# Last expert layer of a ViT/MoE/Mamba tower: results scattered with addition into a table of h in DRAM

## Chip, cores and metric

One core of a Trainium2 chip. The time is the device time of the whole kernel in microseconds (us), from one launch. Engines: TensorE (PE; its weight load is PEld), VectorE (DVE), ScalarE (ACT), GpSimd (POOL), SyncE (SP). SP issues DMAs through the hardware queue, POOL issues the indirect ones through the software queue; both feed the same 16 DMA engines.

## The reference

64 images of 37 tokens, 256 wide, go through a patch embedding, attention, a top-1 mixture of 8 experts, a Mamba-2 block with a gated unit and a layernorm, and at last a top-2 mixture of 8 experts. Only this last layer is touched:

```python
# h: (64, 37, 256); x = layernorm(h) as xt: (2368, 256)
logits = silu(xt @ rw1 + rb1) @ rw2 + rb2
_, idx = top_k(logits, 2)
w = softmax over the two chosen logits            # (n, 8), two non-zero
eo = silu(xt @ we1[e] + be1[e]) @ we2[e] + be2[e] # for each expert e
y = xt + sum_e w[n, e] * eo[n, e]
out = h + y
```

## The kernel before

All 2368 tokens are held as rows of 22 tiles of 111 tokens (`TT` = 111 partitions, `NT` = 22, `NTOK` = 2442 with the padding) in the SBUF tensor `h`. The program is a row of blocks (one per stage), with a barrier of all engines after each, so an engine that has nothing to do in a stage is idle in it.

The last layer has three stages.

**Routing** (`route_top2`, line 901). DVE normalises a tile (line 282, four buffers `ln.xn`), adds it to `h` (line 942), and SP stores it as 111 rows of 1 KB to the DRAM table `x_rows` (line 931, through `rows_of`, line 1588). A buffer is written again only when its store has landed (line 948). PE and ACT compute the router's logits. At the end DVE writes the two softmax weights of every token into `self.scores[0]` and `self.scores[1]`, each [111, 22] (lines 967 and 968).

**Placing** (`Sparse.place`, line 1600). DVE and PE rank the 4736 pairs of token and choice by expert and make blocks of 128 slots, each of one expert: `self.expert` (expert of each of the 44 blocks), `self.source` (token of each slot, the row gathered from `x_rows`) and `self.target` (row of the table `y_rows` that the slot's result goes to: token + choice * 2442, or a spare row of its own for an empty slot; lines 1722 to 1733). SP, POOL and ACT have nothing to do in it. A token's two experts differ, so the 128 rows of one block are all different.

**Experts** (`Sparse.experts`, line 1735), 44 blocks in a software pipeline (`run`, line 44; a number beside a function is its lag in blocks). For block b:

- POOL, in one stream: gather of block b (line 1813, indirect DMA of 128 rows into `xb`, two buffers, free when block b-2 was turned), then the scatter of block b-4 (line 1822, indirect DMA of 128 rows of 1 KB from `yb` into `y_rows`, when `keep_y` is done).
- SP: the expert's weights W1, W2 and biases, only when the expert changes (lines 1847 to 1868).
- PE: `turn` (line 1901), `up` of the block before (line 1914, 32 matmuls), `down` of the block before that (line 1927, 24 matmuls of 256 columns over high and low parts).
- ACT: copy of the turned block (line 1938), SiLU in 8 pieces (line 1950), the high part of hid (line 1956) and of W2 (line 1962).
- DVE: `rest_of_hid` (line 1980), `rest_of_w2` (line 1985), `keep_y` (line 1974: psum + bias2 into `yb`, two buffers; it waits for the store of block b-2).

When all scatters have landed (lines 1871 and 1872), SP reads `y_rows` back into `yg`, both choices of every token, three tiles at a time and each in two cuts of 96 and 15 partitions (`CUTS`, line 1877). DVE adds yg * score to `h` for three tiles in four, in one instruction for each choice (line 1998); POOL does the fourth with a multiplication and an addition (lines 1828 and 1833). SP stores the finished tiles of `h` to the output (lines 1887 and 1889).

The first expert layer (`choices` = 1) uses the same class; its sums stay in `h`.

```python
for b in range(NB + 4):
    if b < NB:
        reused(pool, turned, b, 2)
...
    if b >= 4:
        d = b - 4
        pool.wait_ge(kept2, d * SUB + SUB)
...
```

## Time and profile before

| what | value |
|---|---|
| median of 3 runs | 1583.36 us (1580.97 to 1584.52) |
| time of the profiled execution | 1579.21 us |
| its span, first to last instruction | 1577.4 us |
| mean granted TensorE clock | 0.911 |
| busy PE, PEld, DVE, ACT, POOL | 83%, 74%, 59%, 50%, 29% |

Times inside the trace are us from the start of the span. "Idle before" is time for which an engine waited ahead of such instructions, and the name behind the arrow is what ended the wait. A DMA's packets are its pieces on the DMA engines; "to landing" is from the start of the issuing instruction until the data's semaphore. The stages of the last layer are, in this trace: routing from 1144.6, placing from 1188.9, experts from 1223.9, and from 1541.6, when the last matmul is over, the sums and the output.

### The profile page before, as it was taken

How to read it: one execution, taken by the hardware profiler on the slowest of the kernel's cores; microseconds unless marked ns; L12 is line 12 of the kernel's file. 1: busy time of each engine (PE TensorE's matmuls, PEld its weight loads, DVE VectorE, ACT ScalarE, POOL GpSimd, SP SyncE). 2: the span in 40 equal slices, each digit the busy share in tenths (PEclk: the TensorE clock that was granted, in tenths of full speed). 3: DMA queues.
4: the chain of work that ended last, by engine and by line, in shares of the span. 5: the costliest groups of instructions: out<-in, count | busy, mean ns of one | idle time of the engine just before them, and what ended most of it. 6: DMA issues, size and time to landing. Idle time of an engine off the chain costs nothing. (4 is left out here: it accounts for less than half of the span.)

```text
span 1577.4 us, 30672 instructions
## 1 busy us (share of the span) xinstructions
PE 1309.2 (83%) x10198; PEld 1165.7 (74%) x10198; DVE 925.5 (59%) x1428; ACT 789.3 (50%) x1580; POOL 463.4 (29%) x547
## 2 busy tenths in 40 slices
PE   8899999999994399994648988888681699999990
PEld 6698888888883399994536666665481699999980
DVE  3636666656573455555556668676557255555555
ACT  1334444444441277882644544543250577887770
POOL 2400111111111122222255477575410222222224
PEclk9999999999997699997579999999985899999995
DMA  8300000000002345423000000000010512241226
GB/s 255 96 2 1 7 8 10 7 7 7 8 10 68 130 148 163 136 93 75 21 0 0 1 1 1 1 1 0 1 64 1 198 61 72 97 153 37 91 90 192
DMA packets 44673, 91.21 MB, mean 58 GB/s; under 512 B 10780, under 2 KB 31033, under 8 KB 39976
## 3 DMA queue, kind: packets, MB, share of 16 engines
q1 hardware_dynamic: 36008, 67.50, 13.4%
q0 software_dynamic: 6720, 18.36, 3.6%
q10 hardware_dynamic: 1856, 4.19, 0.7%
q8 instruction: 53, 0.87, 0.2%
q14 instruction: 36, 0.29, 0.1%
HBM read 189.51 MB, written 16.60 MB: 131 GB/s over the span
## 5 line engine op out<-in xcount | busy, mean ns | idle before, releaser
L1914 PE MATMUL ffn_ps<-ffn_xbT,ffn_w 128*128 128x128 f32 x2240 | 266.5, 278 | 2.2 <-DMA ffn_bias<-in_b 2.2
L1914 PEld LDWEIGHTS ffn_ps<-ffn_xbT,ffn_w 128*128 128x128 f32 x2240 | 260.5, 195 | 2.9 <-issue 2.7
L1980 DVE TENSOR_TENSOR ffn_hid_low<-ffn_hid,ffn_hid_high 128x1024 fp32r<-128x1024 f32 x70 | 85.8, 1226 | 206.7 <-ACT ffn_hid_high L1956 206.7
L1950 ACT ACTIVATE ffn_hid<-ffn_ps,ffn_bias 128x128 f32<-128x128 f32 x560 | 159.7, 369 | 93.8 <-PE ffn_ps L1914 93.8
L1985 DVE TENSOR_TENSOR ffn_w_low<-ffn_w,ffn_w_high 128x2048 fp32r<-128x2048 f32 x70 | 160.5, 2292 | 38.0 <-ACT ffn_w_high L1962 38.0
L1927 PE MATMUL ffn_ps<-ffn_w_high,ffn_hid_high 128*128 128x256 f32 x560 | 167.1, 298 | 13.4 <-issue 6.7
L1822 POOL DMA_INDIRECT ffn_y_rows<-ffn_yb,ffn_target x70 | 69.3, 990 | 346.0 <-DVE ffn_yb L1974 346.0
L1927 PE MATMUL ffn_ps<-ffn_w_low,ffn_hid_high 128*128 128x256 f32 x560 | 161.0, 288 | 0.0
L1927 PE MATMUL ffn_ps<-ffn_w_high,ffn_hid_low 128*128 128x256 f32 x560 | 160.9, 287 | 0.0
L1962 ACT ACTIVATE ffn_w_high<-ffn_w 128x2048 fp32r<-128x2048 f32 x70 | 133.2, 1902 | 0.0
L1927 PEld LDWEIGHTS ffn_ps<-ffn_w_high,ffn_hid_high 128*128 128x128 f32 x560 | 109.4, 195 | 19.4 <-issue 19.2
L1813 POOL DMA_INDIRECT ffn_xb<-ffn_x_rows,ffn_source x70 | 68.3, 976 | 150.3 <-POOLq L96 111.3
L1927 PEld LDWEIGHTS ffn_ps<-ffn_w_high,ffn_hid_low 128*128 128x128 f32 x560 | 110.0, 196 | 0.0
L1927 PEld LDWEIGHTS ffn_ps<-ffn_w_low,ffn_hid_high 128*128 128x128 f32 x560 | 109.9, 196 | 0.0
L569 POOL TENSOR_SCALAR attn_ra<-attn_mv 111x1 f32<-111x1 f32 x22 | 4.2, 192 | 324.2 <-DVE attn_mv L832 324.2
L736 ACT ACTIVATE pT<-psT 111x444 f32<-111x444 f32 x88 | 47.5, 540 | 81.8 <-PE psT L655 81.4
L789 DVE TENSOR_REDUCE top<-psS 111x8 f32<-111x888 f32 x44 | 47.6, 1083 | 67.4 <-PE psS L644 67.4
L725 ACT ACTIVATE qk<-psP 128x444 f32<-128x444 f32 x88 | 47.7, 542 | 63.8 <-PE psP L602 63.6
L1956 ACT ACTIVATE ffn_hid_high<-ffn_hid 128x1024 fp32r<-128x1024 f32 x70 | 74.1, 1059 | 2.2
L1258 POOL TENSOR_TENSOR m_R_high<-upto,dA_high 111x888 fp32r<-111x888 f32 x22 | 42.3, 1922 | 94.3 <-PE psSeg L1381 94.3
L1938 ACT ACTIVATE ffn_xbT<-ffn_psX 128x256 f32<-128x256 f32 x70 | 25.4, 363 | 87.6 <-PE ffn_psX L1901 87.6
L412 PE MATMUL psE<-tok_wT,patches 128*111 128x256 f32 x264 | 62.7, 390 | 7.9 <-DMA tok_wT<-in_tok_WT 4.8
(261 smaller groups left out, 3369.6 us busy)
## 6 DMA issues: line engine op xcount, KB each, us to landing
ffn_w<-in_W SPq DMA_DIRECT2D x140, 1024.0 KB
ffn_bias<-in_b SPq DMA_DIRECT2D x70, 128.0 KB
patches<-in_patchesT SPq DMA_DIRECT2D x22, 333.0 KB
ffn_yg<-ffn_y_rows SPq DMA_DIRECT2D x21, 288.0 KB, 4.0
ffn_x_rows<-attn_xr SPq DMA_DIRECT2D x22, 111.0 KB
ffn_x_rows<-ln_xn SPq DMA_DIRECT2D x22, 111.0 KB
out<-h SPq DMA_DIRECT2D x7, 288.0 KB
ffn_xb<-ffn_x_rows,ffn_source POOLq DMA_INDIRECT x70, 2.9
```

What stands on the lines that cost most here:

```text
L412: mm = nc.tensor.matmul(psE[0:TT, k % 2, 0:D], patches[:, k, kc, :], wT[:, kc, :], start=kc == 0, stop=kc == KP - 1)
L725: nc.scalar.activation(qk[:, (k // 2) % 2, 2 * n:2 * n + 2, :], psP[:, qk_unit(t, n) % 2, 0:4 * TT].rearrange("p (c t) -> p c t", c=2), AC ...
L789: nc.vector.tensor_reduce(tv.rearrange("q (p j) -> q p j", p=2), src, AX.X, ALU.max)\
L1813: pool.indirect_dma_start(xb[:, b % 2, j, :], None, self.x_rows, bass.IndirectOffsetOnAxis(ap=self.source[:, at:at + 1], axis=0))\
L1822: pool.indirect_dma_start(self.y_rows, bass.IndirectOffsetOnAxis(ap=self.target[:, at:at + 1], axis=0), yb[:, d % 2, j, :], None).then_inc ...
L1914: mm = nc.tensor.matmul(ps1[:, (s * NU + u) % 4, q * BLOCK:(q + 1) * BLOCK], w1[:, s, kc, f * 128:(f + 1) * 128], xbT[:, s, kc, :], start= ...
L1927: mm = nc.tensor.matmul(ps2[:, (s * SUB + j) % 2, 0:D], x[:, s, f, j * 128:(j + 1) * 128], w[:, s, f, :], start=f + m == 0, stop=f == KF - ...
L1950: ins = nc.scalar.activation(hid[:, f, :], ps1[:, (s * NU + u) % 4, q * BLOCK:(q + 1) * BLOCK], ACT.Silu, bias=bias1[:, s, f:f + 1])
L1956: nc.scalar.activation(hidh[:, s, :, :], hid[:, :, :], ACT.Copy).then_inc(hid_high, 1)
L1962: nc.scalar.activation(w2h[:, s, :, :], w2[:, s, :, :], ACT.Copy).then_inc(w2_high, 1)
L1980: nc.vector.tensor_tensor(hidl[:, k % 2, :, :], hid[:, :, :], hidh[:, k % 2, :, :].bitcast(F32), ALU.subtract).then_inc(hid_low, 1)
L1985: nc.vector.tensor_tensor(w2l[:, k % 2, :, :], w2[:, k % 2, :, :], w2h[:, k % 2, :, :].bitcast(F32), ALU.subtract).then_inc(w2_low, 1)
```

## The change

For the layer with two choices (`self.adding`):

- `x_rows` gets rows of 258 numbers (1032 bytes): 256 of the token and its two scores. The stores of routing fill the first 256. The scores lie in one tensor `score_pairs` [111, 22, 2], which SP stores in the placing stage in one DMA: 2442 pieces of 8 bytes. The gather brings 258 numbers per slot.
- `y_rows` now has one row per token (and the spare rows). SP fills it in the placing stage with `h` (16 DMAs, 2.5 MB). A slot's target is its token, whichever choice; `self.second` says which choice it is.
- On DVE, `pick_score` (two instructions on one column, at lag 0) makes each slot's score from the two gathered, and `keep_y` gets one more instruction that multiplies the block's 128x256 result by it.
- The scatter has `compute_op=ALU.add`: the DMA adds to the row in DRAM. Since two blocks can hit the same row, each scatter waits for the landing of the one before; the first waits for the filling of `y_rows`, and the first gather for the scores. Gathers from block 2 on also wait for `pick_score` of two blocks earlier.
- After the last scatter has landed, one DMA from DRAM to DRAM copies 2368 rows to the output. The reading back, the sums on DVE and POOL and the stores of `h` are gone in this layer.

In the first expert layer nothing moves but some names.

```diff
-        self.x_rows = nc.dram_tensor(name + "_x_rows", (NTOK, D), F32, kind="Internal").ap()
-
-        self.y_rows = nc.dram_tensor(name + "_y_rows", (choices * NTOK + self.groups * 128, D), F32,
-                                     kind="Internal").ap()
+        self.x_rows = nc.dram_tensor(name + "_x_rows", (NTOK, D + (2 if choices == 2 else 0)), F32, kind="Internal").ap()
+
+        self.adding = choices == 2
+        self.y_rows = nc.dram_tensor(name + "_y_rows", (NTOK + self.groups * 128, D), F32, kind="Internal").ap()
+        if self.adding:
+            self.h_rows_in = g["sem"](name + "_h_rows_in")
+            self.scores_in = g["sem"](name + "_scores_in")
         self.g = g
 
     def rows_of(self, i):
 
-        return self.x_rows[i * TT:(i + 1) * TT, :] if isinstance(i, int) else self.x_rows[bass.ds(i * TT, TT), :]
+        return (self.x_rows[i * TT:(i + 1) * TT, 0:D] if isinstance(i, int)
+                else self.x_rows[bass.ds(i * TT, TT), 0:D])
 
     def allocate(self, c):
         sb, n = self.g["sb"], self.name
+        if self.adding:
+            self.second = sb(n + "_of_second", [128, self.groups], c=c)
+            self.score_pairs = sb(n + "_score_pairs", [128, NT, 2], c=c)
...
+        if self.adding:
+            self.scores = [self.score_pairs[:, :, j] for j in range(2)]
+        else:
+            self.scores = [sb(f"{n}_score{j}", [128, NT], c=c) for j in range(self.choices)]
...
+            if self.adding:
+                @block.sync
+                def _(sp):
+                    h = self.g["h"]
+                    with_scores = self.x_rows.rearrange("(i p) d -> p i d", p=TT)[:, :, D:D + 2]
+                    sp.dma_start(with_scores, self.score_pairs[0:TT, :, :]).then_inc(self.scores_in, 16)
+                    for lo in range(0, NT, 3):
+                        hi = min(lo + 3, NT)
+                        rows = self.y_rows[lo * TT:hi * TT, :].rearrange("(n p) d -> p n d", p=TT)
+                        for p, q in CUTS:
+                            sp.dma_start(rows[p:q], h[p:q, lo:hi, :]).then_inc(self.h_rows_in, 16)
...
                 link(nc.vector.tensor_scalar(empty[:], token[:], 0.0, None, ALU.is_lt))
+                if C == 2:
+                    link(nc.vector.tensor_scalar(self.second[:], token[:], float(NTOK), None, ALU.is_ge))
+                    link(nc.vector.scalar_tensor_tensor(out=token[:], in0=self.second[:], scalar=-float(NTOK),
+                                                        in1=token[:], op0=ALU.mult, op1=ALU.add))
                 link(nc.vector.tensor_tensor(empty[:], empty[:], spare, ALU.mult))
                 link(nc.vector.tensor_tensor(empty[:], empty[:], token[:], ALU.add))
                 link(nc.vector.tensor_copy(self.target[:], empty[:]))
-                if C == 2:
-                    link(nc.vector.tensor_scalar(second[:], token[:], float(NTOK), None, ALU.is_ge))
-                    link(nc.vector.scalar_tensor_tensor(out=token[:], in0=second[:], scalar=-float(NTOK),
-                                                        in1=token[:], op0=ALU.mult, op1=ALU.add))
...
-            xb = sb(n + "xb", [128, 2, SUB, D], c=c)
+            xb = sb(n + "xb", [128, 2, SUB, D + (2 if self.adding else 0)], c=c)
+            slot_score = sb(n + "slot_score", [128, 2, NB], c=c)
+            score_gap = sem(n + "score_gap", c)
+            score_picked = sem(n + "score_picked", c)
...
-            yg = sb(n + "yg", [128, C, NT, D], c=c)
+            yg = None if self.adding else sb(n + "yg", [128, C, NT, D], c=c)
...
                         reused(pool, turned, b, 2)
+                        if self.adding:
+                            if b == 0:
+                                pool.wait_ge(self.scores_in, 16)
+                            else:
+                                reused(pool, score_picked, b, 2)
                         for j in range(SUB):
                             at = b * SUB + j
                             pool.indirect_dma_start(
                                 xb[:, b % 2, j, :], None, self.x_rows,
                                 bass.IndirectOffsetOnAxis(ap=self.source[:, at:at + 1], axis=0))\
                                 .then_inc(xb_in[b % 2], 16)
-                    if b >= 4:
+                    if b >= 4 and self.adding:
+                        d = b - 4
+                        pool.wait_ge(y_scaled, d + 1)
+
+                        if d == 0:
+                            pool.wait_ge(self.h_rows_in, 16 * 2 * -(-NT // 3))
+                        else:
+                            pool.wait_ge(stored[(d - 1) % 2], ((d - 1) // 2 + 1) * 16)
+                        pool.indirect_dma_start(
+                            self.y_rows, bass.IndirectOffsetOnAxis(ap=self.target[:, d:d + 1], axis=0),
+                            yb[:, d % 2, 0, :], None, compute_op=ALU.add).then_inc(stored[d % 2], 16)
+                    elif b >= 4:
...
+                if not self.adding:
+                    for _ in sum_tiles(pool, shares[1], add):
+                        pass
...
+                if self.adding:
+                    flat = out.rearrange("b t d -> (b t) d")
+                    sp.dma_start(flat, self.y_rows[0:IMAGES * TOK, :]).then_inc(h_stored, 16)
+                    sp.wait_ge(h_stored, 16)
+                    return
                 for n, (lo, hi) in enumerate(parts):
-                    for j in range(C):
-                        rows = self.y_rows[j * NTOK + lo * TT:j * NTOK + hi * TT, :].rearrange("(n p) d -> p n d", p=TT)
-                        for p, q in CUTS:
-                            sp.dma_start(yg[p:q, j, lo:hi, :], rows[p:q]).then_inc(fetched[n], 16)
-                for j in range(C):
-                    at = j * NTOK + whole * TT
-                    sp.dma_start(yg[0:rest, j, whole, :], self.y_rows[at:at + rest, :]).then_inc(fetched[-1], 16)
-                if out is not None:
-                    flat = out.rearrange("b t d -> (b t) d")
-                    for lo, hi in parts:
-                        wait_summed(sp, hi)
-                        rows = flat[lo * TT:hi * TT, :].rearrange("(n p) d -> p n d", p=TT)
-                        for p, q in CUTS:
-                            sp.dma_start(rows[p:q], h[p:q, lo:hi, :]).then_inc(h_stored, 16)
-                    wait_summed(sp, NT)
-                    sp.dma_start(flat[whole * TT:, :], h[0:rest, whole, :]).then_inc(h_stored, 16)
-                    sp.wait_ge(h_stored, 16 * (2 * len(parts) + 1))
+                    rows = self.y_rows[lo * TT:hi * TT, :].rearrange("(n p) d -> p n d", p=TT)
+                    for p, q in CUTS:
+                        sp.dma_start(yg[p:q, 0, lo:hi, :], rows[p:q]).then_inc(fetched[n], 16)
+                sp.dma_start(yg[0:rest, 0, whole, :], self.y_rows[whole * TT:whole * TT + rest, :])\
+                    .then_inc(fetched[-1], 16)
...
+                    if self.adding:
+                        at = slice(b, b + 1) if isinstance(b, int) else bass.ds(b, 1)
+                        dve.wait_ge(score_picked, b + 1)
+                        dve.wait_ge(kept2, b + 1)
+                        nc.vector.tensor_scalar(yb[:, s, 0, :], yb[:, s, 0, :], slot_score[:, 1, at], None,
+                                                ALU.mult).then_inc(y_scaled, 1)
+
+                def pick_score(b, k):
+                    if not self.adding:
+                        return
+                    s = k % 2
+                    at = slice(b, b + 1) if isinstance(b, int) else bass.ds(b, 1)
+                    dve.wait_ge(xb_in[s], since(b, k, 16 * SUB))
+                    first, second = xb[:, s, 0, D:D + 1], xb[:, s, 0, D + 1:D + 2]
+                    nc.vector.tensor_tensor(slot_score[:, 0, at], second, first, ALU.subtract)\
+                        .then_inc(score_gap, 1)
+                    dve.wait_ge(score_gap, b + 1)
+                    nc.vector.scalar_tensor_tensor(out=slot_score[:, 1, at], in0=slot_score[:, 0, at],
+                                                   scalar=self.second[:, at], in1=first,
+                                                   op0=ALU.mult, op1=ALU.add).then_inc(score_picked, 1)
...
-                run(dve, NB, 2, [(1, rest_of_hid), (1, rest_of_w2), (2, keep_y)])
+                run(dve, NB, 2, [(0, pick_score), (1, rest_of_hid), (1, rest_of_w2), (2, keep_y)])
+                if self.adding:
+                    return
...
-        return (np.arange(groups)[None] * 128 + np.arange(128)[:, None] + choices * NTOK + 1).astype(np.float32)
+        return (np.arange(groups)[None] * 128 + np.arange(128)[:, None] + NTOK + 1).astype(np.float32)
```

## Rows read from the trace of the kernel before

**Rows 1.** Busy time by stage: us, busy us (instructions) per engine, clock, DMA share, GB/s.
```profile
1144.60:1188.90 44.30, 35.40 (x308) 34.64 (x308) 26.68 (x103) 21.06 (x68) 4.69 (x4) 0.85 0.17 57
1188.90:1223.90 35.00, 6.28 (x68) 5.80 (x68) 26.74 (x48) 0.00 (x0) 0.00 (x0) 0.50 0.00 0
1223.90:1541.60 317.70, 303.81 (x2552) 299.16 (x2552) 169.15 (x131) 239.81 (x485) 85.44 (x87) 0.97 0.29 99
1541.60:1577.40 35.80, 0.00 (x0) 0.00 (x0) 22.54 (x35) 0.00 (x0) 16.41 (x21) 0.55 0.73 207
```

**Rows 2.** Chain of waits, 1500 to 1578: start us, us, what.
```profile
1520.34 0.22 PE ffn_psX L1901 x2
...
1541.73 0.43 DVE ffn_yb L1974
...
1542.43 2.38 DMA ffn_y_rows<-ffn_yb,ffn_target
...
1544.88 0.35 SPq L1877
...
1548.40 4.43 DMA ffn_yg<-ffn_y_rows
```

**Rows 3.** Timeline of the last 36 us: start us, us, engine, line.
```profile
1549.91 22.82 DVE L1998 SCALAR_TENSOR_TENSOR h<-ffn_yg,ffn_score,h 111x256 f32<-111x256 f32 x34 [7.76 <-DMA ffn_yg<-ffn_y_rows]
...
1572.78 0.24 SPq L1889 DMA_DIRECT2D out<-h  x1
```

**Rows 4.** Waits of SP from 1540: us in total, times, longest.
```profile
SPq L1746 <- DMA out<-h: 3.3, 1, 3.3
```

**Rows 5.** Line 282, 1144 to 1182: duration min/median/max ns; then idle time before it, times.
```profile
L282 DVE TENSOR_SCALAR ln_xn<-h,ln_mv,ln_rstd x22: 406/412/414, 1146.4 to 1178.1; 111x256 f32 x12, 111x256 f32<-111x256 f32 x10
...
  DMA ffn_x_rows<-ln_xn: 6.6, 10
```

**Rows 6.** DMA issues, whole run: count, KB each, median us to landing.
```profile
ffn_yg<-ffn_y_rows SPq DMA_DIRECT2D x21, 288.0 KB, 4.0
...
ffn_xb<-ffn_x_rows,ffn_source POOLq DMA_INDIRECT x70, 2.9
...
ffn_y_rows<-ffn_yb,ffn_target POOLq DMA_INDIRECT x70, 2.4
```

**Rows 7.** DMA queue from 1547 to 1557: packets, MB, share of 16 engines.
```profile
q1 hardware_dynamic: 2953, 2.77, 101.7%
```

**Rows 8.** DMA traffic from 1225 to 1240.
```profile
DMA packets 1245, 5.00 MB, mean 333 GB/s; under 512 B 445, under 2 KB 573, under 8 KB 732
```

**Rows 9.** DMA queue from 1170 to 1178.
```profile
q1 hardware_dynamic: 580, 0.58, 20.4%
```

**Rows 10.** Timeline, placing and the start of the experts.
```profile
1193.50 0.17 DVE L1681 TENSOR_SCALAR ffn_count<-ffn_psRank 111x8 f32<-111x8 f32 x1 [2.83 <-PE ffn_psRank L1654]
...
1223.91 1.08 POOL L1813 DMA_INDIRECT ffn_xb<-ffn_x_rows,ffn_source  x1 [74.01 <-POOLq L96]
1224.05 0.39 SPq L1852 DMA_DIRECT2D ffn_w<-in_W  x1
```

**Rows 11.** DMA queue from 66 to 70, small tables.
```profile
q1 hardware_dynamic: 1469, 0.25, 32.9%
```

**Rows 12.** Groups on DVE, experts, 1250 to 1541: busy, mean ns, idle before, releaser.
```profile
L1980 DVE TENSOR_TENSOR ffn_hid_low<-ffn_hid,ffn_hid_high 128x1024 fp32r<-128x1024 f32 x42 | 51.5, 1226 | 103.2 <-ACT ffn_hid_high L1956 103.2
L1974 DVE TENSOR_TENSOR ffn_yb<-ffn_ps,ffn_bias 128x256 f32<-128x256 f32 x42 | 17.5, 417 | 0.0
```

**Rows 13.** Timeline of POOL in the experts.
```profile
1510.67 0.99 POOL L1822 DMA_INDIRECT ffn_y_rows<-ffn_yb,ffn_target  x1 [4.40 <-DVE ffn_yb L1974]
1511.96 0.97 POOL L1813 DMA_INDIRECT ffn_xb<-ffn_x_rows,ffn_source  x1 [0.30 <-issue]
1517.59 0.99 POOL L1822 DMA_INDIRECT ffn_y_rows<-ffn_yb,ffn_target  x1 [4.66 <-DVE ffn_yb L1974]
1524.26 0.99 POOL L1822 DMA_INDIRECT ffn_y_rows<-ffn_yb,ffn_target  x1 [5.68 <-DVE ffn_yb L1974]
```

12 lines of the change are left out of this document (4 added, 8 removed).

## The prediction, made before the changed kernel was run

> **What bounds the kernel now.** First the table by stage, for where an engine is saturated. In the experts' stage PE is busy 303.8 of 317.7 us; in routing the DMA share is 0.17; in placing SP, POOL and the DMA engines do nothing for 35.0 us (POOL x0, DMA share 0.00); and in the last 35.8 us PE does nothing [rows 1]. So an operation that the change puts beside the experts is free while PE's feed holds, one in placing is free while it ends within 35 us, and what it takes from the last stage is taken from the time. Next, the chain of waits, for what the last stage consists of: keep_y of the last block (to 1542.16), the scatter (issued 1542.43, 2.38 us to landing), SP's first read issued at 1544.88, the reads, the sums [rows 2]. The timeline shows 34 sums on DVE from 1549.91 to 1572.73 and the last store issued at 1572.78 [rows 3]; SP waits 3.3 us for it [rows 4] and the span ends at 1577.4, about 1.1 us later. DVE's sums, not the transfers, set this end.
>
> **The tail, removed and put in its place.** From the end of keep_y, 1542.16:
> - One more pass on DVE over 128x256: 0.41 us, the normalisation on 111x256 [rows 5], and 0.05 for its semaphore (SP follows the scatter's landing by 0.07 [rows 2]): 1542.62.
> - POOL starts 0.27 us after DVE, as now [rows 2]: 1542.89.
> - The scatter with addition. No such DMA is in the trace. A plain one lands in 2.4 us and a gather, which reads DRAM, in 2.9 [rows 6]. Below: 2.4, the addition costs nothing. Above: 5.3, a reading and a writing one after the other. A whole-queue cost under 2.4 is excluded, since a read is added and nothing removed. I take 3.5, nearer the plain scatter, as packets and POOL's work are the same and the eight rows of a DMA engine can overlap: 1546.39, and SP issues at 1546.45.
> - The copy of 2368 x 1024 B = 2.42 MB, DRAM to DRAM. A part without bandwidth: a read of 288 KB (0.295 MB) lands in 4.0 us [rows 6], of which 1.1 at 277 GB/s, leaves 2.9. The rate: the tail's reads fill all 16 engines with 1 KB packets and move 2.77 MB in 10 us, 277 GB/s [rows 7]: 8.75 us. Ends: 333 GB/s, that of the weights' window [rows 8], 7.3 us; half of 277, as one memory now reads and writes, 17.5 us. I take 277, since the packets of the row table are the same. Landed 11.65 us after issue: 1558.10.
> - The last 1.1 us stay: end at 1559.2 against 1577.4, **-18.2 us**.
>
> The Trainium skill ("DMA: Bandwidth & Descriptors", "Why a DMA increments its semaphore by 16 and not by 1") says that a DMA runs on the largest number of engines up to 16 that divides the slowest dimension of both sides. By it 2368 rows get all 16. The trace agrees for the stores of 111 rows, below.
>
> **Routing.** The 22 stores of normalised tiles keep their 111 packets of 1 KB, but rows of `x_rows` now start every 1032 bytes. This stage is held by these stores: between 1170 and 1178, 580 packets take 20.4% of 16 engines, so 3.3 engines, 45 ns a packet [rows 9]; DVE waits ten times for such a store before it may normalise [rows 5]. A tile is 37 packets on each of three engines, so one more nanosecond per packet is 22 x 37 = 814 ns. Ends: 0 (same bytes and count), and 10 ns, the distance to the tail's 55 ns (101.7% of 160 engine-us / 2953 packets [rows 7]), 8.1 us. I take 2 ns, near the end that changes nothing: **+1.6 us**. The Trainium skill ("DMA: Bandwidth & Descriptors", "How a descriptor splits into AXI transactions") has a descriptor that does not start on 256 bytes split into one transaction more; by it this term would be about one beat in 33, an estimate of 1 us.
>
> **Placing.** SP issues the scores' DMA at the start of the stage, about 1189.1, then 16 stores of h. Before, SP's next DMA is W1 at 1224.05, and POOL's first gather starts at 1223.91 [rows 10]: 35 us of cover. The h rows are 2.5 MB in about 153 packets per engine: at 45 ns 6.9 us, hidden. The scores are 2442 pieces of 8 bytes. Their side in SBUF has 111 partitions as its slowest dimension, like the stores of routing, so I put them on three engines too: 814 pieces each. All fits if a piece takes under (35 - 6.9) / 814 = 34.5 ns. No write of this kind is in the trace. Below: small reads, 32.9% of 64 engine-us over 1469 packets, 14 ns [rows 11], so 11.7 us. Above: two 1 KB packets, a reading and a writing of the memory's line, 90 ns, so 73 us. I take the small reads as nearest in bytes: **0**, covered by the idle queue; rival B is where that cover is gone. DVE's list of placing is the same in number; only reordered.
>
> **Experts, on DVE.** Per block two instructions on a column, 0.17 us each like the shortest of placing [rows 10], the multiplication 0.41, three waits of about 0.05: 0.9 us. DVE idles 103.2 / 42 = 2.46 us per block before `rest_of_hid`, for ACT [rows 12]; keep_y has no idle time before it, and all the new work comes between it and that wait. So 1.5 us stay: **0**. If cover were short, the high and low parts would be late and PE with them, 44 times. `pick_score` waits for a gather that landed long before: the last block's gather is issued at 1511.96 [rows 13] and, with 2.9 us, is there at 1514.9, while PE turns it at 1520.34 [rows 2].
>
> **Experts, on POOL.** Behind the scatter's new wait stands the gather of five blocks on, and behind it PE's `turn`. Scatters are issued at 1510.67, 1517.59, 1524.26: one per 6.8 us [rows 13]. A scatter is 0.46 later through DVE, and the one before it has landed after 3.5 us, or 5.3 at the upper end: under 6.8, no wait, and the gather's 5.4 us of lead becomes 4.9. POOL issues as much as before. **0**.
>
> **Sum.** -18.2 + 1.6 = -16.6. Against the profiled execution's own 1579.21 us that is 1562.6; the median of the three runs lies 4.2 above it, so I forecast 1583.4 - 16.6 = **1566.8 us**. Its own range: below, -1.1 (scatter) -1.5 (copy) -1.6 (routing) and 3 for the spread of runs, 1560; above, +1.8, +8.75, +6.5, near 1582 with not all at once.
>
> **Rivals.**
> - **B, the scores' pieces are slow (slower).** Place: the queue of three DMA engines at the start of the experts. W1 sits in the same queue and gather 0 waits for the scores. Price: 814 pieces at 90 ns and 6.9 us, minus 35: 45 us, so 1612. It decides against the change from (35 - 6.9 + 16.6) / 814 = 55 ns a piece; at 45 ns it costs 8.5. For it: nothing in the trace writes so little to DRAM, and three engines do the work of 16. Against it: small reads at 14 ns. Chance 0.11 above 55 ns. The Trainium skill ("DMA: Bandwidth & Descriptors", "Specifications") holds that below 512 bytes a DMA engine reads, modifies and writes. That speaks for this rival, and no row here shows it.
> - **C, additions do not fit in a block.** Each must land before the next; over 6.8 us POOL's chain replaces PE as the bound, at 43 x (L - 6.8). With L = 8 that is 51.6, and 4.5 more in the tail: 1623. It turns at L = 7.1, where both reach 16.6. Against it is 5.3 as the sum of both ways. 0.06.
> - **D, the copy runs on one engine.** Three engines move 72 GB/s (0.58 MB in 8 us [rows 9]), one 24: 101 us in place of 8.75, so 1659. 0.04.
> - **E, the gain is eaten** by a copy at half rate with routing at its upper end and a score piece near 40 ns: 1580 to 1587. 0.04.
> That the change does nothing is excluded: the sums leave the program, and a block's 128 targets are all different.
>
> **Chances.** Forecast 0.75; B, C and D 0.21; E 0.04. 0.2% is 3.2 us, about what can be told from no change here. Faster 0.75, same 0.04, slower 0.21. The range 1558 to 1590 holds the forecast with its unknown costs, E and the mild part of B; C, D and the rest of B are left out.
>
> **What would show it.** Right: after the last keep_y one multiplication of about 0.4 us, a scatter landing in 2.4 to 5.3 us, one copy of 10 to 13 us, no sums; idle time before `rest_of_hid` down to about 1.5 us, PE still over 95% busy in the experts; the first W1 and gather landing as now. Wrong: PE idle at the experts' start with the gather waiting for the scores (B), POOL's scatters spaced over 7 us (C), 24 GB/s in the last stage (D), tiles of routing over 1.7 us apart.

## The result and the profile after

The changed kernel takes 1577.09 us (median of eight runs, 1569.81 to 1579.33), against 1583.94 for the kernel before (eight runs, 1580.5 to 1586.7). The ratio is 0.9948, with a 95% interval of 0.9930 to 0.9966 (the two medians alone give 0.9957). So it is faster, by 6.9 us between the medians where 16.6 were forecast. The profiled execution took 1578.43 us with a span of 1576.6; it is the second slowest of the eight.

The busy time by stage of the kernel after, with the columns and stages of [rows 1]; the experts end at the last keep_y:

```profile
1147.12:1195.40 48.28, 36.95 (x308) 35.15 (x308) 26.41 (x103) 21.92 (x68) 4.68 (x4) 0.89 0.17 53
1195.40:1230.27 34.87, 6.28 (x68) 5.79 (x68) 26.74 (x48) 0.00 (x0) 0.00 (x0) 0.50 0.33 73
1230.27:1560.42 330.15, 310.37 (x2552) 304.93 (x2552) 199.40 (x263) 239.98 (x485) 137.94 (x87) 0.95 0.39 96
1560.42:1576.60 16.18, 0.00 (x0) 0.00 (x0) 0.78 (x2) 0.00 (x0) 1.55 (x1) 0.61 0.51 158
```

Placing costs nothing. The tail shrinks from 35.67 us (from the start of the last keep_y, 1541.73 in [rows 2], to 1577.4) to 16.18, so -19.5. Routing grows by 3.8 to 4.0 us, by where its end is put. The experts grow from 317.8 us to 330.15: 12.3 us that the prediction put at nothing. Upstream of routing the code is unchanged, but the stage starts 2.5 us later; over the kernels of this study that start lies between 1142.6 and 1150.8, so it is spread.

The last instructions, in the timeline of the kernel after:

```profile
1560.42 0.42 DVE L2010 TENSOR_TENSOR ffn_yb<-ffn_ps,ffn_bias 128x256 f32<-128x256 f32 x1 [4.89 <-PE ffn_ps L1963]
1560.96 0.35 DVE L2016 TENSOR_SCALAR ffn_yb<-ffn_yb,ffn_slot_score 128x256 f32<-128x256 f32 x1
1561.59 1.55 POOL L1856 DMA_INDIRECT ffn_y_rows<-ffn_yb,ffn_target  x1 [4.24 <-DVE ffn_yb L2016]
1565.37 0.65 SPq L1918 DMA_DIRECT2D out<-ffn_y_rows  x1
```

The scatter with addition lands 3.8 us after its start (3.5 forecast), although POOL needs 1.55 us to issue it, where a plain one took 0.99 [rows 13]. The copy runs at full width and lands in 10.2 us (11.65 forecast).

Where the experts' 12.3 us went is seen in PE's waits, 1235 to 1560 (engine line waited for: us in total, times, longest):

```profile
PE ffn_psX L1937 <- DMA ffn_xb<-ffn_x_rows,ffn_source: 11.0, 2, 9.4
PE ffn_ps L1950 <- DMA ffn_bias<-in_b: 6.5, 3, 2.2
```

The first line is the start of the stage and the same in both kernels (11.1 us before). The second is new. PE's first matmuls of a block (`up`) wait three times for the semaphore of W1 and its bias, each time at a change of expert. Before, W1 was there. The expert changes seven times, at blocks 2, 10, 17, 25, 26, 38 and 42 counted from zero; the waits are at 26, 38 and 42, and at the other four PE waits 0.11 us for W1 at most. The timeline around the last of the three, kernel after:

```profile
1524.90 1.59 POOL L1856 DMA_INDIRECT ffn_y_rows<-ffn_yb,ffn_target  x1 [3.10 <-DVE ffn_yb L2016]
1526.52 1.23 DVE L2036 TENSOR_TENSOR ffn_hid_low<-ffn_hid,ffn_hid_high 128x1024 fp32r<-128x1024 f32 x1 [1.43 <-ACT ffn_hid_high L1992]
1526.80 1.82 POOL L1844 DMA_INDIRECT ffn_xb<-ffn_x_rows,ffn_source  x1 [0.30 <-issue]
1527.14 3.74 PE L1950 MATMUL ffn_ps<-ffn_xbT,ffn_w 128*128 128x128 f32 x32
...
1528.45 0.34 SPq L1895 DMA_DIRECT2D ffn_w<-in_W  x1
...
1536.43 5.46 PE L1950 MATMUL ffn_ps<-ffn_xbT,ffn_w 128*128 128x128 f32 x32 [2.19 <-DMA ffn_bias<-in_b]
```

and the same change in the kernel before (its scatter and gather are the first two of [rows 13]):

```profile
1512.88 1.22 DVE L1980 TENSOR_TENSOR ffn_hid_low<-ffn_hid,ffn_hid_high 128x1024 fp32r<-128x1024 f32 x1 [2.49 <-ACT ffn_hid_high L1956]
...
1513.50 3.74 PE L1914 MATMUL ffn_ps<-ffn_xbT,ffn_w 128*128 128x128 f32 x32
...
1514.78 0.34 SPq L1852 DMA_DIRECT2D ffn_w<-in_W  x1
...
1520.40 3.74 PE L1914 MATMUL ffn_ps<-ffn_xbT,ffn_w 128*128 128x128 f32 x32
```

Count from the start of `up` of the block ahead of the change. Before, the gather is issued 1.54 us ahead of it and its issue has ended by -0.57; after, it is issued at -0.34 and ends at +1.48. W1 is issued at +1.28 before and +1.31 after. So the gather's rows have moved on top of W1's first microseconds. Before, W1 had 5.6 us from its issue (1514.78) to the `up` that needs it (1520.40), and with the collision they aren't enough. Each wait of 2.1 to 2.2 us costs 3.9 us, because the `up` behind it takes 5.46 us and not 3.74: after the idle time the granted clock over that stretch is 0.69 (a mix of its two levels, 1.2 and 2.4 GHz), while it is 1.00 in the same 32 matmuls ahead of the change. Three times 3.9 are 11.7 of the 12.3 us.

The gather's delay has three parts. Its start comes 1.20 us later against `up`: 0.6 us because the scatter ahead of it takes 1.59 us to issue and not 0.99, and 0.6 because VectorE's scaling stands ahead of that scatter. By then VectorE's next operation, `rest_of_hid` (hid_low in the rows), has already begun, 0.28 us ahead of the gather; before, it began 0.92 us behind the gather's start. That is the third part: the gather's issue takes 1.82 us and not 0.97. All 36 gathers of the kernel after that start while this operation runs take 1.26 to 1.85 us and end 0.86 to 0.87 us behind its end; all 37 of the kernel before in which it begins later take 0.97.

The DMA queues in 2 us behind W1's issue, from 0.6 us after its start (q0 is POOL's gathers and scatters, q1 SP's loads; packets, MB, share of 16 engines), first after, 1529.1 to 1531.1:

```profile
q0 software_dynamic: 30, 0.11, 74.4%
q1 hardware_dynamic: 4, 0.03, 9.5%
```

and before, 1515.4 to 1517.4, where the gather is through:

```profile
q1 hardware_dynamic: 49, 0.40, 67.2%
```

W1 has moved 0.03 MB in place of 0.40. The 30 packets of the gather hold the engines for 74.4% of 32 engine-us, 0.79 us each; ahead of W1 in the kernel before, from 1513.2 to 1515.2, they took 0.21 (48 packets, 32.0% of the same span).

### The profile page after: what moved, and what is told of

It reads as the page before. It is cut to its first block and busy times, and to the rows that moved or that the text cites. A ratio compares the mean times of both kernels' runs of the same rounds, so it can differ in the third digit from the quotient of the medians.

```text
span 1576.6 us, 30977 instructions
## 1 busy us (share of the span) xinstructions
PE 1318.7 (84%) x10198; PEld 1172.3 (74%) x10198; DVE 934.7 (59%) x1526; ACT 790.3 (50%) x1580; POOL 497.2 (32%) x527
## 5 line engine op out<-in xcount | busy, mean ns | idle before, releaser
L1950 PE MATMUL ffn_ps<-ffn_xbT,ffn_w 128*128 128x128 f32 x2240 | 272.4, 282 | 8.8 <-DMA ffn_bias<-in_b 8.7
L1950 PEld LDWEIGHTS ffn_ps<-ffn_xbT,ffn_w 128*128 128x128 f32 x2240 | 266.0, 198 | 10.1 <-issue 10.1
L1844 POOL DMA_INDIRECT ffn_xb<-ffn_x_rows,ffn_source x70 | 95.1, 1359 | 162.1 <-POOLq L96 115.3
L1258 POOL TENSOR_TENSOR m_R_high<-upto,dA_high 111x888 fp32r<-111x888 f32 x22 | 38.2, 1738 | 99.7 <-PE psSeg L1381 99.7
## 6 DMA issues: line engine op xcount, KB each, us to landing
out<-ffn_y_rows SPq DMA_DIRECT2D x1, 2368.0 KB, 10.2
```

Of the source, the lines that this page charges most:

```text
L1844: pool.indirect_dma_start(xb[:, b % 2, j, :], None, self.x_rows, bass.IndirectOffsetOnAxis(ap=self.source[:, at:at + 1], axis=0))\
L1950: mm = nc.tensor.matmul(ps1[:, (s * NU + u) % 4, q * BLOCK:(q + 1) * BLOCK], w1[:, s, kc, f * 128:(f + 1) * 128], xbT[:, s, kc, :], start= ...
```

## The experiments

The table holds all runs. Each ratio is to the kernel before as it was run beside that kernel, with medians of 1582.2 to 1584.2 us, so medians of different rows can differ by 1 or 2 us for that alone. Stages are those of each profiled execution: routing to the first counting matmul of placing (1.7 to 1.9 us further than in the stage tables), experts from the first gather to the last keep_y, the tail behind that; W1 is PE's waits for W1 in the experts, of 0.2 us or more. The experts' column holds spread that has nothing to do with W1: `up` of block 4 starts between 36.5 us (e9) and 40.5 us (e8) behind the first gather, ahead of any wait for W1, and from `up` of the last block to the last keep_y it is 13.5 us (e9) to 15.8.

```
                          median   ratio   95% interval   routing experts tail  W1 waits
before                     1583.9                         46.2   317.8   35.7   none
after                      1577.1  0.9948  0.9930-0.9966  50.0   330.2   16.2   3: 6.5
e1  no addition            1565.7  0.9889  0.9865-0.9912  50.1   317.8   14.8   1: 0.9
e13 no scale, no pick      1567.4  0.9896  0.9871-0.9921  50.2   320.0   15.1   1: 1.6
e3  W1 first               1574.5  0.9946  0.9925-0.9967  50.1   324.9   15.9   none
e5  before, W1 first       1586.7  1.0023  1.0004-1.0043  46.5   318.5   36.2   1: 0.2
e4  before, gather 0.6 late 1583.9  1.0001  0.9986-1.0017  46.3   320.4   36.2   1: 1.5
e8  before, gather 2.0 late 1594.5  1.0067  1.0047-1.0086  46.1   330.9   35.2   3: 6.0
e7  before, travel alone   1587.1  1.0032  1.0021-1.0043  50.1   317.0   37.8   none
e2  pitch 1280             1572.4  0.9931  0.9910-0.9952  46.5   324.9   16.2   3: 5.7
e9  gather first           1569.6  0.9926  0.9907-0.9944  50.1   318.9   17.5   4: 3.6
e10 e9, pitch 1088         1568.3  0.9916  0.9899-0.9934  48.8   325.0   15.4   4: 3.4
e11 e9, pitch 1280         1566.7  0.9894  0.9866-0.9923  46.4   325.5   18.8   4: 4.2
e12 e11, W1 first          1569.0  0.9911  0.9888-0.9935  46.5   323.2   15.5   2: 1.1
```

The waits fall on blocks 26, 38 and 42 counted from zero, and in e9, e10 and e11 also, with 0.2 to 0.3 us, on block 10 (one of the expectations counts from one).

### Which part of the change makes the gather late

```diff
# e1, the scatter in the experts
-                            yb[:, d % 2, 0, :], None, compute_op=ALU.add).then_inc(stored[d % 2], 16)
+                            yb[:, d % 2, 0, :], None).then_inc(stored[d % 2], 16)
```

> The changed kernel, with its 44 scatters writing instead of adding (so of a token's two results only the one written last stands in the table: the additions are left out). Everything else stays: the scale on VectorE, the gather of 1032-byte rows, the stores at that pitch. Theory T (the loss in the experts is three W1 loads at a change of expert that collide with a gather that comes too late, and the gather is late because POOL takes 1.59 us instead of 0.99 to issue a scatter with addition): POOL's scatter back at about 1.0 us, the gather issued 0.6 us earlier, and at most one or two of the three W1 waits of 2.2 us (each 4.0 us with the half clock behind it) go, so the time falls by 4 to 12 us against the changed kernel (ratio to before 0.987 to 0.992). Rival A (it is the traffic of the additions themselves, 144 packets in place of 48 and the reads of the table): all three waits go, experts back at 318 us, ratio about 0.987. Rival G (the gather itself, 1.65 us instead of 0.97 on POOL and VectorE's added scale ahead of the scatter, makes it late): nothing returns but the tail's own 1 us, ratio 0.994. The scatter's landing in the tail should be 2.4 instead of 3.7 us, and the routing of rows (+3.8 us) unchanged.

Without the addition the experts are back at 317.8 us. PE's waits and POOL's scatters in e1:

```profile
PE ffn_ps L1950 <- DMA ffn_bias<-in_b: 0.9, 1, 0.9
```

```profile
L1856 POOL DMA_INDIRECT ffn_y_rows<-ffn_yb,ffn_target x44 | 43.5, 989 | 204.0 <-DVE ffn_yb L2016 204.0
```

The kernel leaves the addition out, so its result is not that of the others. The time came out 11.4 us below the changed kernel's median (9.3 by the ratios), as theory T has it at its upper end. It doesn't separate T from rival A, as both expected it. Rival G is out: the gather, too, is back at 0.97 us.

The other half, VectorE's share taken away and the addition left; this kernel leaves the scores out of the result:

```diff
# e13
-                                reused(pool, score_picked, b, 2)
+                                pass
...
-                        pool.wait_ge(y_scaled, d + 1)
+                        pool.wait_ge(kept2, d + 1)
...
-                        dve.wait_ge(score_picked, b + 1)
-                        dve.wait_ge(kept2, b + 1)
-                        nc.vector.tensor_scalar(yb[:, s, 0, :], yb[:, s, 0, :], slot_score[:, 1, at], None,
-                                                ALU.mult).then_inc(y_scaled, 1)
...
-                run(dve, NB, 2, [(0, pick_score), (1, rest_of_hid), (1, rest_of_w2), (2, keep_y)])
+                run(dve, NB, 2, [(1, rest_of_hid), (1, rest_of_w2), (2, keep_y)])
```

> The changed kernel without VectorE's three added instructions of a block (the two that pick the score, the one that scales), and POOL waiting for the bias addition instead: the scores are left out of the result, the additions and the 1032-byte rows stay. It is the other half of the run without additions: there VectorE's part stayed and the three W1 waits went. POOL's scatter can start 0.7 us earlier, and the gather behind it too. Theory D (additions make POOL 0.6 us longer at the scatter, VectorE's part makes it 0.7 us later, and it is their sum, with the gather's own lengthening where VectorE's next subtraction begins inside it, that puts the gather on W1's start): the gather begins at about 1.0 us before the turn instead of 0.3, its issue shrinks or stays at 1.7 us, and the three waits for W1 shrink to one to two of up to 1.5 us; experts 318 to 324 us, ratio 0.987 to 0.991. Rival X (the additions alone do it, whatever VectorE adds): three waits of about 2 us, experts 328 to 330 us, ratio 0.993 to 0.995.

One wait of 1.6 us is left, experts 320.0 us. So theory D holds in the main: with the addition alone or VectorE's part alone the waits at blocks 38 and 42 are gone and 0.9 to 1.6 us are left at 26, and together they make the loss. In e1 and e13 the gather of these blocks starts 0.93 to 1.09 us ahead of `up`, still ahead of `rest_of_hid`, which begins 0.6 us ahead of `up`, and its issue stays at 0.97 to 0.99 us. With both it starts 0.35 us ahead of `up`, behind `rest_of_hid`, and the lengthening comes on top. That is the step in the price; the expectation has the order of the two the wrong way round, as the gather is longer when VectorE's operation has begun first.

### Is it enough that the gather is late

```diff
# e4 (512 columns) and e8 (1536 columns), kernel before
+                        if C == 2 and b >= 4:
+                            nc.gpsimd.memset(idle[:, :], 0.0).then_inc(held, 1)
+                            pool.wait_ge(held, b - 3)
...
```

> The kernel before, which computes the same, with one thing added: from the fifth block of the last layer's experts on, POOL clears a 128 x 512 tile that nobody reads, and waits for it, ahead of each gather. No addition, no longer rows, no scale. It makes every gather and every scatter behind it later by the memset's duration, which I put at 0.5 to 1.5 us. Theory T (a gather late by 1 to 2 us collides with W1): the three waits for W1 appear in the kernel before, 1 to 2.2 us each, with the half clock behind them, and the experts grow by 6 to 12 us, ratio 1.004 to 1.008. Rival A (only the additions' traffic slows W1): W1 waits stay at zero, experts 318 us, ratio 1.000. If the delay is under 0.7 us, T allows a ratio between 1.000 and 1.004, and the profile's W1 landing decides.

The memset took 0.55 us. One change of the three lost 1.5 us, the others nothing, and the time didn't move measurably. That alone proves little, so it was made longer.

> The kernel before, which computes the same, with the delay of the earlier run made three times as long: a 128 x 1536 tile is cleared ahead of each gather from the fifth block on, which I put at 1.65 us and 0.25 for the wait, so that the gather's issue ends about as late in the turn as in the changed kernel (2 us later than before). No addition, no scale, no longer rows. Theory L (it is enough that the gather is late: its transfers then lie on the start of W1's): PE waits for W1 at the changes at blocks 26, 38 and 42, 1 to 2.2 us each, the half clock behind them, experts 324 to 330 us, ratio 1.004 to 1.008. Rival A (lateness alone does little; the additions slow the gather's own packets, which took 0.9 us of an engine each at a change after, against 0.29 before): the gather's packets stay at about 0.3 us, W1 waits come to at most one or two of under 1 us, ratio 1.000 to 1.003.

This is the changed kernel's picture without one addition in it. POOL at the last change in e8:

```profile
1524.59 0.99 POOL L1827 DMA_INDIRECT ffn_y_rows<-ffn_yb,ffn_target  x1 [2.55 <-DVE ffn_yb L1979]
1525.58 1.40 POOL L1814 MEMSET ffn_idle<- 128x1536 f32 x1
1527.25 1.59 POOL L1818 DMA_INDIRECT ffn_xb<-ffn_x_rows,ffn_source  x1 [0.27 <-POOL ffn_idle L1814]
```

PE's waits in the experts:

```profile
PE ffn_ps L1919 <- DMA ffn_bias<-in_b: 6.0, 3, 2.3
```

and the queues in 2 us behind W1's issue, 1529.3 to 1531.3:

```profile
q0 software_dynamic: 22, 0.09, 55.9%
q1 hardware_dynamic: 1, 0.01, 2.7%
```

The same three waits, +13.1 us in the experts; some 2 of these stand ahead of block 4, whose gather is the first to be delayed, and the three waits with the lower clock behind two of them make 9.5. A late gather is enough for the loss. The end of its issue at this change, counted from the start of `up` (W1 is issued at +1.15 to +1.33), and the wait that follows, each from its timeline:

```
before -0.57  none     e13 -0.10  none     e4 -0.02  none     e1 +0.01  none
e9     -0.29  0.3      e8  +1.45  2.3      e2 +1.47  2.2      after +1.48  2.2
```

The gather's packets are slow here too (0.81 us each), and its issue is 1.59 us long, so neither is a property of the addition: rival A, that only the additions' traffic does it, is refuted. The additions and the longer rows aren't needed for the loss.

Lateness is not all, though. At the change at block 10 the gather is just as late, its issue ends at +1.45 to +1.47 in e8, e2 and the kernel after and W1 is issued at about +1.3, and PE waits 0, 0 and 0.11 us. At blocks 17 and 25 it ends 0.6 us behind W1's issue in all three, and there is no wait for W1. The queues in e8 at block 10, 1306.2 to 1308.2:

```profile
q1 hardware_dynamic: 44, 0.36, 59.7%
q0 software_dynamic: 48, 0.13, 28.2%
```

There the gather's packets take 0.19 us each and W1 moves 0.36 MB. What makes them slow at 38 and 42 and not at 10 is open.

Nor does a wait always cost more than itself. In e2 the wait at block 42 is as long, and the granted clock over the `up` behind it is 1.00:

```profile
1530.34 3.83 PE L1953 MATMUL ffn_ps<-ffn_xbT,ffn_w 128*128 128x128 f32 x32 [2.21 <-DMA ffn_bias<-in_b]
```

### Can it be moved

```diff
# e3, and e5 on the kernel before
-                run(sp, NB, 2, [(1, load2), (0, load1), (1, load_bias2)])
+                run(sp, NB, 2, [(0, load1), (1, load2), (1, load_bias2)])
```

> The changed kernel, with SP's order in a turn of the experts changed alone: the load of W1 ahead of the load of W2 (which waits for a later buffer). W1 can then be issued up to 1.9 us earlier at a change of expert, and nothing else is different. Theory T (three W1 loads late by 2.2 us, each 4.0 us with the half clock behind it): the waits of PE for W1 fall from three of 2.2 us to none above 0.5 us, `up` at blocks 27, 39 and 43 takes 3.7 instead of 5.46 us, the experts go from 330 to 318 us, and the time falls by 9 to 12 us against the changed kernel (ratio to before about 0.987 to 0.989). Rival (the W1 wait is bandwidth lost to the scatter's and gather's transfers, whenever W1 starts): the wait moves with the load and falls only in part; ratio 0.991 to 0.994. A second rival: W2 is then the late one, PE waits for it at `down` and the gain is gone; ratio 0.994 or above.

The ratio, 0.9946, is that of the changed kernel. PE's waits in e3:

```profile
PE ffn_ps L1963 <- DVE ffn_w_low L2041: 6.5, 4, 2.8
PE ffn_ps L1963 <- issue: 6.5, 4, 3.2
```

W1's waits are gone and W2's low half is late in their place: the second rival, in part (experts 324.9 us). In the kernel before these two rows are 3.3 us in one wait and 3.4 in one. The expectation of 318 us was wrong by 6.9. Is it the order alone?

> The kernel before with SP's order alone changed, as in the run of the changed kernel with W1 loaded first; it computes the same. That run took PE's waits for W1 away and put waits for W2's low half in their place, 6.5 us in all. Theory C (the weights of a change are late by the sum of what moves at the change, whichever load comes first, and in the kernel before that sum just fits): here no wait of PE for W1 appears, and those for W2 stay at 3.3 us as in the kernel before, ratio 0.999 to 1.001. Rival O (the order itself makes W2 late, with or without additions): PE's waits for W2's low half grow by 2 to 5 us, each with the half clock behind it, ratio 1.002 to 1.004, and the run with W1 first said nothing of the additions.

In the kernel before the order costs 0.7 us in the experts, which is within their spread, and the wait for W2's half is 2.7 us, where it was 3.3; so there all of a change fits but for 0.2 us, and theory C stands for the experts. The median is 0.2% above before, with an interval that starts at 1.0004; its profiled execution (1578.9) is the fastest of its twelve and doesn't show where, so that part is open.

```diff
# e9: the gather of block b + 1, which stood behind the scatter of block b - 4, now stands ahead of it
-                for b in range(NB + 4):
+                for b in range(NB + (5 if self.adding else 4)):
...
-                    if b >= 4 and self.adding:
-                        d = b - 4
+                    if b >= 5 and self.adding:
+                        d = b - 5
...
```

> The changed kernel, with POOL's order in a turn of the last experts swapped: the gather of a block ahead of the scatter with addition that stood before it. The additions, their 144 packets, the scale and the row length all stay. The gather can be issued from the moment the scores of its buffer are picked (2.3 us before the turn), 1.6 us earlier than now; the scatter comes 1.3 us later, which nothing but its yb buffer waits for. Theory T (the three W1 loads are slowed by the gather that was queued behind the addition): gather back to 0.97 us on POOL, its packets to 0.3 us, W1 waits at most one of under 1 us, experts at 318 to 321 us, ratio 0.986 to 0.990. Rival A (the additions' own packets, which now lie on W1's start, slow it): the three waits stay at 1.5 us or more each, ratio 0.993 to 0.997. The routing (+3.8 us) is unchanged, and the tail is longer by nothing or 0.3 us.

The experts take 318.9 us with all additions in them, though some 2 us of the gain are no more than a quick start of the stage, and 1.4 a quick end. The ratio, 0.9926, lies between the ranges of both theories, with an interval that overlaps the changed kernel's, and the tail is 1.3 us longer, where 0.3 was the most expected. The gather's issue is 0.99 us; now it is the scatter that can start behind `rest_of_hid`, and 32 of its issues take 1.59 to 2.59 us, most of them ending 1.46 to 1.48 us behind the end of that operation. PE's waits for W1 in e9:

```profile
PE ffn_ps L1950 <- DMA ffn_bias<-in_b: 3.6, 4, 2.7
```

At blocks 38 and 42, 0.3 us is left of 2.2, more than in e1, e4 and e13, whose gathers come later. At block 26, where the two loads of one change and W1 of the next follow each other without a gap, 2.7 us stay (with the lower clock behind it in e10 and e11, 5.46 and 6.76 us of `up`, and without it here, 3.83). So theory T is right for two changes. For the third something of A may be, as the additions' packets now lie on the loads; no run without the addition has this order, so that is not shown.

### The routing of rows

> The kernel before with the travel of the scores alone: the table of x at a pitch of 1032 bytes, a transfer of 2442 pieces of 8 bytes into its last two columns (of h's first two, which nobody reads) that the first gather waits for, and gathers of 1032 bytes. Scores are still applied at the end, scatters write to a table of two results per token as before, and the result is the same. Theory P: the routing of rows grows by 3.4 to 3.9 us (packets 45 to 52 ns), placing by nothing, the gathers stay at 0.97 us on POOL and no W1 wait appears: ratio 1.002 to 1.003. Rival (the row of 1032 bytes, which is not a whole number of the 1 KB packets, also slows the gathers): gather over 1.2 us, W1 waits of 0.5 us or more, ratio 1.004 or above.

Its edit is the part of the diff that makes the rows of `x_rows` 1032 bytes, in the kernel before. It grows routing by 3.9 us, leaves gathers at 0.97 us and PE with no wait for W1 above 0.15 us, and costs 0.32% in all, a little over the expected range: theory P. The scores' travel is no part of the loss in the experts.

```diff
# e2; e10 has 16, e10 and e11 with the swap of e9
-        self.x_rows = nc.dram_tensor(name + "_x_rows", (NTOK, D + (2 if choices == 2 else 0)), F32, kind="Internal").ap()
+        self.x_rows = nc.dram_tensor(name + "_x_rows", (NTOK, D + (64 if choices == 2 else 0)), F32, kind="Internal").ap()
...
```

The buffers and transfers of the scores widen with it, to 64 columns a row, so the gather brings 1280 bytes.

> The changed kernel, with the table of x at a pitch of 1280 bytes in place of 1032: 64 more columns instead of two, of which the first two are the scores and the rest zeros (POOL clears them once, under the routing). The scores travel as 2442 pieces of 256 bytes, the gather moves rows of 1280 bytes. Theory P (the stores of rows cost more per packet, 51.8 instead of 45 ns, because a row of 1024 bytes at a pitch of 1032 no longer starts on a boundary): the packets go back to 45 ns, SP's own time for one of these stores from 36.0 to 32.1 us, the routing from 48.3 to 44.5 us. Rival Q (the pitch has no part in it; the loss is in how many engines take a store, or is spread of the run): 36 us stays. The gather: at 1280 bytes a row it may be longer or shorter than 1.65 us; if its length is the odd pitch too, it falls to about 1.0 us and one or two of the three W1 waits go with it (4 us each). Ratio to before: 0.991 to 0.993 if only the routing returns, 0.985 to 0.989 if the gather does also, 0.995 if neither.

DMA queue in 15 us of routing, at a pitch of 1032 (kernel after), 1088 (e10) and 1280 bytes (e2):

```profile
q1 hardware_dynamic: 940, 0.94, 20.3%
```

```profile
q1 hardware_dynamic: 980, 0.98, 20.3%
```

```profile
q1 hardware_dynamic: 1086, 1.08, 20.4%
```

The share times 240 engine-us over the packets: 51.8, 49.7 and 45.1 ns, against 45 at a pitch of 1024 [rows 9]. Theory P holds, and routing is 3.5 us shorter. The gather stays at 1.5 to 2.0 us, so its length has nothing to do with the pitch. W1's waits are 1.3, 2.2 and 2.2 us, with the lower clock behind one.

> The changed kernel with the swap of POOL's order of the run beside it, and the rows of x at a pitch of 1088 bytes (16 more columns in place of 2, the last 14 zeros). Pitch theory with a boundary of 64 bytes: SP's time for the stores and the packets' time go back as they did at 1280 bytes (52 to 45 ns), the routing from 50.0 to 46.5 us, and the time falls 3.5 us below the run with the swap alone. With a boundary of 256 or 512 bytes, nothing returns, and the two runs agree. If the swap does what theory T says and the boundary is 64 bytes, the ratio is 0.984 to 0.988, the best of all kernels here.

64 bytes are not the boundary, and 1088 is not as bad as 1032 either, so neither case of the expectation came: 1088 gives back 1.3 of the 3.9 us. The experts in this execution are 325.0 us, mostly through block 26.

> The changed kernel with both cures: POOL's gather ahead of the scatter with addition, and the rows of x at a pitch of 1280 bytes (64 more columns, the first two the scores). From the runs so far: routing 46.5 instead of 50.0 us (the 1280-byte run), experts 319 instead of 330 us (the swap's run), or 325 us if the wait at the block with two changes behind each other turns out as in the run at 1088 bytes (W1 late by 2.6 us and the half clock behind it there). If the two add up: 6.9 + 3.5 us under the swap's start, so 3.5 us below the swap alone, 14.7 us below the changed kernel, ratio 0.986 to 0.990. Rival (longer rows make the gather's transfer longer, 160 KB instead of 132 KB a block, and W1 late again): experts 325 us or more, ratio 0.992 or above.

The ratio, 0.9894, lies in the expected range, but its profiled execution lost 6.2 us at block 26 (a wait of 3.2 us, and 6.76 us of `up` for 3.83), so I can't say that the two cures add up as reckoned; the median is only 2.9 us under e9's. It beats the kernel before by 1.06% and lies, median against median, 10 us under the changed one (8.5 by the ratios).

> The kernel with the gather first and the pitch of 1280 bytes, and SP's load of W1 ahead of that of W2 as well. In the run without this the waits at the changes at blocks 38 and 42 were down to 0.4 us and the one at block 26 was 3.2 us with 2.9 us of half clock behind it. Theory: with the gather early, W1 first takes the wait at block 26 away at the price of W2's: experts 318 to 322 us, ratio 0.985 to 0.988, the best kernel. Rival: the earlier W1 now starts on the gather's packets, which end about as W1 started before; waits of 1 us or more come back at blocks 38 and 42 or as waits for W2; experts 325 us or more, ratio 0.989 or above.

Nearer the rival: the wait at block 26 is gone, but waits of 0.5 us for W1 come at 38 and 42 and more for W2, experts 323.2 us, no faster than e11.

## Why the prediction was right and wrong

**Direction and tail: right.** The sums were the end, and their removal is the gain. Measured against the terms: the scale 0.35 us (0.41), POOL 0.28 behind it (0.27), the scatter 3.7 to 3.8 (3.5), the copy 10.2 (11.65), the tail -19.5 (-18.2). The copy has 80 packets for 2.42 MB, 64 of them over 8 KB, not packets of 1 KB like the row table's; without the 2.9 us that don't depend on size it moves 331 GB/s, so it came out at the lower end of its term and not at the 277 GB/s that I took.

**Placing: right.** The scores' 2442 pieces went at 22 ns each (509 in 2 us at 35.7% of 16 engines), under the 34.5 ns that decided, and were through about 9 us after the issue, the rows of h by 1214; the first gather came at 1230.27. Rival B fell by this row:

```profile
q1 hardware_dynamic: 509, 0.00, 35.7%
```

The pieces' time adds up to 5.7 engines', where I had reckoned with three. D and E did not come. C came in a small way that cost PE nothing that its waits show. Three scatters, each some 5 us behind the start of a late `up`, waited for the landing of the one before, and stand 9.0, 9.4 and 9.7 us behind it, where 6.8 is the period. POOL's waits for it, 1230 to 1561:

```profile
POOL ffn_y_rows L1856 <- DMA ffn_y_rows<-ffn_yb,ffn_target: 19.3, 3, 8.1
```

**Routing: mechanism right, size off.** It measured +3.8 us where the term had 1.6: 6.8 ns more per packet, not 2. The factor was too high as well: at 814 ns of stage for each nanosecond 6.8 ns would have been 5.5 us. I placed it near the end that changes nothing for no better reason than that bytes and count stay. Experiments at 1088 and 1280 bytes show that the address decides. The Trainium skill ("DMA: Bandwidth & Descriptors", "How a descriptor splits into AXI transactions") lets a transaction start only on 256 bytes. By that rule, 1280 costs nothing and 1088 something, and the trace agrees with both (45.1 and 49.7 ns). My estimate of one beat in 33 misapplied it: it took every row as 8 bytes off, while row i starts 8i bytes past a boundary (less whole multiples of 256) and the bytes ahead of it, back to the boundary, count too. Averaged over the rows, an estimate by the same section is 4.25 beats more in 32 at 1032, 13%, and 3 more at 1088, 9%; measured are 15% and 10%.

**"Experts, on POOL ... 0": the step that failed.** The term was 0 and measured 12.3 us. It asked whether scatter and gather fit their own period (6.8 us) and whether PE's `turn` still had its rows, and both are so, but for the three scatters above. Three things were missing. It said that POOL "issues as much as before": a scatter with addition takes 1.59 us to issue, not 0.99. It had the gather 0.5 us later and no longer: it started 1.2 us later, behind the start of VectorE's `rest_of_hid`, and its issue then took up to 0.85 us more. And it looked for the one who waits for the gather, not for who shares the DMA engines with it. The gather had 4.9 us of lead to spare, but its issue ended only 1.85 us ahead of W1's. At blocks 38 and 42 it could lose 0.6 of them (e1, e4, e13) and not 2.0 (e8); at block 26 0.6 already cost 0.9 to 1.6 us.

**"Experts, on DVE ... 0": right as far as it went.** The idle time ahead of `rest_of_hid` is 1.58 us a block, where 1.5 was forecast:

```profile
L2036 DVE TENSOR_TENSOR ffn_hid_low<-ffn_hid,ffn_hid_high 128x1024 fp32r<-128x1024 f32 x43 | 52.7, 1226 | 67.8 <-ACT ffn_hid_high L1992 67.8
```

VectorE was never short. But its 0.6 us sit ahead of POOL's scatter, and so count toward the gather's delay. Of the signs that were to show the forecast right, one failed for the same reason: PE was to stay over 95% busy in the experts, and 310.37 of 330.15 us are 94%.

**The sum.** By the stages of the two profiled executions it is -19.5 (tail) + 4.0 (routing) - 0.1 (placing) + 12.3 (experts) = -3.3 us, and with the 2.5 us by which routing starts later -0.8, the difference of their spans. By the medians it is -6.9. The profiled execution of the kernel before (1579.21) is faster than all eight of its timed runs, and that of the kernel after is among its slowest, so this pair shows less of the gain than there is. The changed kernel's runs spread over 9.5 us, perhaps because not each of them has all three waits with the lower clock behind them. A single profile can't tell.

## What to carry to other kernels

When an operation gets longer on a queue that issues transfers, don't only ask whether its own consumers still get their data: ask which transfer now overlaps another, and read the slack of the tightest load at its worst moment (here three changes of expert in 44 blocks), not the mean of the stage. See also which operation of another engine the issue now starts behind. A wait of 2 us on TensorE can cost 4, through the clock behind it. Rows to which a few bytes were added kept their price here at a pitch of 1280 bytes, and not at 1088 or 1032. Putting the queue's urgent gather ahead of its patient scatter took two of the three waits down to 0.3 us (e9), for 1.3 us more in the tail; the ratio went from 0.9948 to 0.9926, with intervals that overlap.

## What was not expected of the hardware

- **A scatter with addition costs POOL 1.59 us to issue, a plain one 0.99**, wherever no long VectorE operation is under way as it starts, and in the idle tail too (1.55). It moves 144 packets of at most 1 KB, the plain one 48.
- **A gather's issue is held up by a VectorE operation of 1.23 us that has begun before it**, and ends 0.85 to 0.87 us behind that operation's end: all 36 such gathers of the kernel after and all 36 of e8, 1.26 to 1.85 us long. When the operation begins inside the issue, even 0.03 us into it, the issue isn't longer: 0.97 us in all 37 of before, 0.94 to 0.97 in all 38 of e1. The Trainium skill ("SBUF — State Buffer", "SBUF: two separate sides") says that VectorE with two inputs in SBUF and a GpSimd operation that reads SBUF lock the port pair that both use, and that whichever starts first keeps the other out until its end. The trace agrees for VectorE first (the operation reads hid and hid_high, the 0.86 us come behind its end). It doesn't show the other direction, as VectorE's operation takes 1.22 to 1.23 us also when it begins inside a gather's issue. All this was read from the timelines; no run varied the offset alone.
- **At the changes at blocks 38 and 42, gather packets under way behind W1's issue take 0.8 us instead of 0.2, and W1 moves next to nothing until they are through** (after and e8). At block 10, with the gather as late, they take 0.19 us in e8. Why the packets get slow is open.
